# Moving gates, a result, one transpose, one eviction and two store pieces in a GNN + FFN kernel

**Trace summary.** One profiled execution on the slowest core, in us unless ns is written; L12 is line 12 of the kernel. 1 busy time (PEld: TensorE's weight loads), 2 busy tenths in 40 slices (PEclk: granted clock), 3 DMA queues, 4 the chain that ended last, 5 costly groups with the idle time before them and its releaser, 6 DMA issues.

```text
span 179.5 us, 3363 instructions
## 1 busy us (share of the span) xinstructions
PE 167.3 (93%) x1184; PEld 119.5 (67%) x1184; DVE 147.6 (82%) x366; ACT 88.0 (49%) x176; POOL 61.7 (34%) x99
## 2 busy tenths in 40 slices
PE   5999899999999999999999998999999999979960
PEld 3666577777777776765766667776867676847830
DVE  3689899999998989699667848975897789988882
ACT  3682466657546565532013433831774186585800
POOL 6491447836538270390014231111211130440000
PEclk9999999999999999999999999999999999999995
DMA  5967992264685565775100000000100110203033
GB/s 145 318 235 147 356 320 61 54 124 86 113 167 125 101 111 97 147 143 96 54 0 0 4 0 0 0 4 0 59 0 4 57 59 0 61 20 96 20 98 114
DMA packets 21564, 16.13 MB, mean 90 GB/s; under 512 B 15383, under 2 KB 16145, under 8 KB 21546
## 3 DMA queue, kind: packets, MB, share of 16 engines
q1 hardware_dynamic: 21342, 15.66, 35.2%
q0 software_dynamic: 96, 0.23, 0.4%
q10 hardware_dynamic: 108, 0.01, 0.0%
HBM read 10.02 MB, written 5.86 MB: 89 GB/s over the span
## 4 chain that ended last, share of the span: by engine, by line
PE 61%; DVE 18%; POOL 8%; ACT 5%; issue 5%; DVEq 1%; POOLq 0%; ACTq 0%
PE p_A L615 7%; PE p_A L556 5%; PE p_S L592 4%; PE p_S L596 4%; PE p_S L593 4%; PE p_G L592 4%; PE p_G L596 4%; PE p_G L593 4%; POOL rstd L385 3%; DVE wn_raw L840 3%; PE p_G L715 3%; PE p_S L715 2%; PE p_G L716 2%; PE p_S L716 2%; ACT wn_hi L486 2%
## 5 line engine op out<-in xcount | busy, mean ns | idle before, releaser
L384 POOL TENSOR_SCALAR ve<-squares 125x1 f32<-125x1 f32 x20 | 5.2, 260 | 60.7 <-ACT wn_hi L486 42.4
L929 DVE TENSOR_TENSOR hot_row<-places,key_col 128x960 f16<-128x960 f16 (+1 forms) x28 | 20.7, 738 | 3.8 <-PE p_A L615 3.8
L715 PE MATMUL p_G<-g_hi,adj 125*125 125x512 f16 x50 | 19.1, 381 | 0.0
L715 PE MATMUL p_S<-g_hi,adj 125*125 125x512 f16 x50 | 19.0, 380 | 0.0
L716 PE MATMUL p_G<-g_lo,adj 125*125 125x512 f16 x50 | 18.9, 379 | 0.0
L716 PE MATMUL p_S<-g_lo,adj 125*125 125x512 f16 x50 | 18.9, 379 | 0.0
L929 DVE TENSOR_TENSOR hot_col<-places,key_col 128x1008 f16<-128x1008 f16 (+1 forms) x28 | 18.6, 663 | 0.0
L486 ACT ACTIVATE wn_hi<-wn_raw,neg_mean 125x512 f32<-125x512 f32 x10 | 7.2, 720 | 22.8 <-DVE neg_mean L837 22.8
L372 POOL TENSOR_TENSOR x_all<-x_all,bet 125x512 f32<-125x512 f32 x10 | 15.5, 1560 | 8.3 <-DVE hot_col L929 8.3
L615 PEld LDWEIGHTS p_A<-hot_col,hot_row 128*120 128x120 f16 x220 | 14.6, 133 | 2.3
L458 ACT ACTIVATE s_all<-p_S 125x512 f32<-125x512 f32 x10 | 6.0, 597 | 19.8 <-PE p_S L597 18.9
(11 more groups left out here) (178 smaller groups left out, 432.8 us busy)
## 6 DMA issues: line engine op xcount, KB each, us to landing
counts<-count_stage SPq DMA_DIRECT2D x27, 117.2 KB, 4.3
adj<-counts SPq DMA_DIRECT2D x10, 312.5 KB, 4.7
x_all<-in_x SPq DMA_DIRECT2D x10, 256.0 KB, 6.9
result<-s_all SPq DMA_DIRECT2D x10, 224.0 KB
wn_raw<-in_w_neigh_t SPq DMA_DIRECT2D x4, 256.0 KB, 4.5
ws_raw<-in_w_self_t SPq DMA_DIRECT2D x4, 256.0 KB, 5.8
w_raw<-in_w_t SPq DMA_DIRECT2D x2, 512.0 KB, 7.7
result<-s_all SPq DMA_DIRECT2D x10, 26.0 KB
```

The costliest lines, as they stand in the source:

```text
L715: pe.matmul(p_N[i % 2][0:ROWS, :], adj[:, b, src_tile], g_hi[:, b, :], start=(b == 0), stop=False)
L929: ins = dve.tensor_tensor(hot[:, q, 0:chunks, :].rearrange("p c (r t) -> p c r t", t=2), places[:, 0:n].rearrange("p (r t) -> p r t", t=2) ...
```

**Timings so far.**

| | before |
|---|---|
| median of 3 runs | 181.01 us (181.0 to 181.78) |
| profiled execution, its own time | 181.31 us |
| its span in the trace | 179.5 us |
| TensorE matmul busy | 167.3 us (93%) |
| VectorE busy | 147.6 us (82%) |
| ScalarE busy | 88.0 us (49%) |
| GpSimd busy | 61.7 us (34%) |

**Task.**

```python
h = layernorm(x)
neigh = segment_sum(h[dst] @ W_neigh.T + b_neigh, src) / max(deg, 1)
x = x + layernorm(h + relu(h @ W_self.T + b_self + neigh)) * gamma + beta
t = layernorm(x)
probs, idx = top_k(softmax(t @ router_w.T), 2)   # 64 experts, each keeps 512 tokens
y = gelu(t @ w1.T + b1) @ w2.T + b2
x = x + y * (sum of the kept probs)
```

**Change tried.** Four engines get another order, and no arithmetic changes. ScalarE evicts the first turned tile before the fourth split of the neighbour weight. TensorE does the output products of tile 7 before it turns tile 9. VectorE makes the gates of pair 2 before it centres tile 9, normalises tile 8 before tile 9's output, and tile 9 behind result 5 and tile 8's low part. The short store pieces of tiles 8 and 9 (13 rows each) are issued by ScalarE, after its last exponentials, instead of by SyncE.

```diff
@@ sync
                 sp.dma_start(out[i * ROWS:i * ROWS + STORED, :], s_all[0:STORED, i, :]).then_inc(stored, 16)
-                sp.dma_start(out[i * ROWS + STORED:(i + 1) * ROWS, :], s_all[STORED:ROWS, i, :]).then_inc(stored, 16)
+                if i < TILES - 2:
+                    sp.dma_start(out[i * ROWS + STORED:(i + 1) * ROWS, :], s_all[STORED:ROWS, i, :]).then_inc(stored, 16)
@@ scalar
-            for k in range(KC):
+            for k in range(KC - 1):
                 act.wait_ge(wn_in[k], 16)
                 split_hi(wn_raw[:, k, :], wn_hi[:, k, :])
...
             turned_high_h(0)
+            act.wait_ge(wn_in[KC - 1], 16)
+            split_hi(wn_raw[:, KC - 1, :], wn_hi[:, KC - 1, :])
...
             exponentials(PAIRS - 1)
+            for i in range(TILES - 2, TILES):
+                act.wait_ge(out_done, i + 1)
+                act.dma_start(out[i * ROWS + STORED:(i + 1) * ROWS, :], s_all[STORED:ROWS, i, :]).then_inc(stored, 16)
@@ tensor
             ffn_out(TILES - 4)
+            ffn_out(TILES - 3)
             turn_xn(TILES - 1)
-            ffn_out(TILES - 3)
             hidden(PAIRS - 1)
@@ vector
             mean_2(TILES - 2)
+            gates(PAIRS - 3)
             centre(TILES - 1)
+            norm_2(TILES - 2)
             gnn_out(TILES - 1)
             mean_2(TILES - 1)
-            norm_2(TILES - 2)
-            gates(PAIRS - 3)
             result(TILES - 6)
             hidden_low(PAIRS - 2)
-            norm_2(TILES - 1)
-            xT_low(TILES - 2)
             best_logits(PAIRS - 2)
             result(TILES - 5)
+            xT_low(TILES - 2)
+            norm_2(TILES - 1)
             sum_chosen(PAIRS - 3)
             xT_low(TILES - 1)
```

**Predicted.** It took the tail to be bound by a chain between VectorE and TensorE, no engine full. Sum: 181.0 + 1.1 (TensorE order) - 0.4 (last store) - 0.25 (early eviction) = about 181.5 us, range 180.7 to 182.1.

**Outcome.** Slower: a run takes 0.57% more time than it did.

The changed kernel takes 182.1 us (median of 19 runs, 181.47 to 184.0) against 181.0 us for the kernel before in the same runs: a ratio of 1.0057, with a 95% interval of 1.0042 to 1.0071. That is 0.57% of 181.0, or 1.0 us, slower by the ratio; the medians differ by 1.1 us. The profiled execution's span went from 179.5 to 180.4 us.

A forecast was written before the change was run, and what follows sets the result against it.

The forecast's parts named there:

- main mechanism: TensorE tail: tile 9's transpose, eviction and low part, no longer covered by tile 7's FFN products, make hidden products 1.1 us late.
- the prediction's opening: In the tail no engine is full; a chain passing between VectorE and TensorE sets the end.
- 1.86 us for the way: Tile 9's way to the hidden products: transpose 0.59, eviction 0.59 and low part 0.68, one after the other.
- 3.1 us for the products of both tiles: FFN tiles 6 and 7 on TensorE: 2 x 1.56 us from 160.8, so tile 9's transposes start near 163.9.
- 165.8 us for the hidden products: Forecast start of the hidden products on TensorE, against 164.73 before: 1.1 us late.
- an earlier result 4: VectorE's new order: with the low hidden part about 0.2 us earlier, FFN tile 6 starts near 160.8 instead of 160.99.
- the last stores: End of kernel: the last store piece on another queue starts some 0.5 us earlier, of which 0.4 is counted.
- strongest way to a slower kernel: Last store limited by its transfer and early gain lost to load waits, so all 1.1 us stays: 182.1 us.
- the other half: Start of kernel: the early gain is lost to waits for loads.
- The early eviction: Start: tile 0's eviction no longer waits behind a split; of 0.35 us perhaps 0.25 reaches the long TensorE stage.

**Why the prediction was right in its main mechanism and short in its size.**

The forecast was 181.5 us, a loss of 0.5 us with 0.3% and so within half a per cent; the measured loss is 0.57%, 182.1 us, the upper end of the range given. The outcome it held most likely, a change within half a per cent (0.66), missed narrowly; slower had 0.24.

**The main cause, as forecast: tile 9's transposes were put behind tile 7's FFN products.** After the transposes come ScalarE's eviction, VectorE's low part and the hidden products that wait for it. Before, tile 7's products covered that way: TensorE was busy for 3.68 of the 3.74 us from tile 6's products to the hidden products. So the prediction's opening, that no engine is full in the tail, does not hold for this stretch. Now TensorE idles 1.39 us in it, and the stretch is 1.32 us longer. With the old TensorE order put back and all else left as changed, the kernel took 181.15 us, the same as the kernel before (ratio 0.9986). With that order alone changed in the kernel before, it took 182.98 us (ratio 1.0114). From the start of tile 6's products to the hidden products the prediction had counted 5.0 us, and 5.06 were measured: its 1.86 us for the way left out 0.12 us of hand-overs, and its 3.1 us for the products of both tiles were 3.08. That its 165.8 us for the hidden products is close to the measured 165.69 is in part luck, since it held no gain from the start of the kernel, and the changed kernel's trace ran 0.51 us early there and lost 0.29 of it on the way.

**VectorE's new order: the gain was seen, its cost was not priced.** The prediction counted 0.2 us for an earlier result 4 (VectorE's last step for tile 4, which frees the PSUM bank that tile 6's products need) and an earlier low hidden part. Counted from tile 8's output, tile 8 is normalised 0.31 us earlier and tile 6's products start 0.14 us earlier. The order also puts tile 9's normalising at 162.15 us instead of 160.85. In the changed kernel this is hidden, since tile 9's transposes come late anyway. With the old TensorE order it shows: TensorE then waits 0.38 us for it, and the stretch to the hidden products is 0.41 us longer than before, against the 0.14 us won ahead of it. The moves inside VectorE's order were not tried one by one. The two reorderings belong together. VectorE's order brings result 5 forward, so that tile 7's products follow tile 6's without a gap, and the stretch from tile 6's products to the hidden products is 5.06 us with both orders new, 5.73 us with TensorE's alone, 4.15 us with VectorE's new and TensorE's old, and 3.74 us with neither.

**The step that failed: the last stores.** The prediction counted 0.4 us for issuing the last short store piece half a microsecond earlier, from ScalarE instead of SyncE. The issues did end earlier: 0.35 us after the last result on SyncE and 0.40 us on ScalarE (177.51 and 177.56 against 177.16 us), where it had been 0.97 us (177.15 against 176.18). The end of the kernel did not follow. With the store pieces alone moved, the ratio was 1.0006 (0.9989 to 1.0022), and in the traces the way from the last result to the end became about 0.1 us shorter at most. The transfers limit it: the DMA engines are 78 to 100% busy for 1.5 us at the end, in both kernels, and before they were already fully busy when the last piece was issued. The prediction had named this as one half of its strongest way to a slower kernel, 182.1 us; the other half, a gain at the start that is lost again, was not borne out. That the measured median is the same 182.1 us is therefore luck in part. The Trainium skill, "DMA: Bandwidth & Descriptors", section "Issuing engines are not separate DMA queues", says that DMAs started by different engines run on the same 16 DMA engines, and that starting them on several at once saves only the starting engine's time. The trace agrees: the last issue ended 0.6 us earlier after the last result, and the end of the span came at most 0.1 us earlier.

**The early eviction was about right.** ScalarE now evicts the first turned tile before it splits the last part of the neighbour weight, and the prediction let 0.25 us of that through. Alone it gave a ratio of 0.9973 (0.9951 to 0.9996), a gain of 0.1 to 0.9 us. The three traces with it normalise tile 2, just ahead of the long TensorE stage, 0.2 us earlier on average than the three without, though single traces overlap.

**The sum of the parts.** By the traces: -0.2 for the early eviction, -0.1 at most for the stores, and for the two reorderings together +1.32 in the stretch less 0.14 ahead of it, 1.2, where the prediction had 1.1. That gives 0.9 us against 1.0 measured. Left open is the wait of 0.29 us on GpSimd ahead of tile 8's output, which this sum leaves out. From tile 2's normalising to tile 8's output the changed kernel's trace has 136.75 us and the five others 136.46 to 136.48, although the run with TensorE's order put back has the same instructions up to there, so it may belong to that one execution.

**What to carry to other kernels.**

When a step hands a tile from TensorE to a second and a third engine and back, put work that needs nothing from them on TensorE behind it, and count the way back, here 1.99 us from the first transpose to the product that needs it, against the work that is left. Reorderings on two engines should be tried apart as well as together: here VectorE's order softened what TensorE's cost, but each made the way longer, and the kernel with neither, and the early eviction alone, had the lowest median (180.85 us). Before moving a last store to another queue, look at whether the DMA engines are busy after the last issue.

**What the runs showed of the hardware.**

The same GpSimd operation on one column took between 0.19 and 0.96 us in these traces. Four of the longer ones of the changed kernel (0.96, 0.45, 0.28 and 0.38 us) ended 0.04 to 0.05 us after a VectorE operation with two inputs in SBUF, the longest at 154.35 us after one that ran until 154.31. The GpSimd operation behind the longest then took 0.55 us, against 0.88 us in the kernel before, where it met the VectorE operation in turn. The Trainium skill, "SBUF — State Buffer", section "SBUF: two separate sides", describes a pair of ports that GpSimd and VectorE hold one at a time, for a whole instruction. The trace agrees, with 0.96 us where the operation outlasted two VectorE operations against 0.36 us where it outlasted one.

A DMA issue was not shorter for a smaller piece: 0.32 us for a piece of 224 KB on SyncE, and for a piece of 26 KB 0.40 us on SyncE and 0.36 to 0.37 us on ScalarE.
